# Own row fetched by one gather, biases summed on TensorE, light tiles first, lists reloaded in two transfers

## The diff under test

A node's query, key, value and x now stand in one HBM row of four parts. One gather per tile brings them into a ring buffer (a duo of its own, scored as one slot), ScalarE copies x out of it, and neighbours are gathered as half rows. The lists leave out the node itself, so the slots per tile go from 256 to 231 in all; the first phase takes it out of the candidates by one more match-and-replace per tile. In the last layer the own rows are stored by place and loaded without an index. The two bias rows are split into three bfloat16 parts each, and a matmul of three rows of ones adds them into PSUM. Tiles go in the order of `PAIR_ORDER`, and the sort computes places in that order, so the lists come back in two transfers. The ring has 22 buffers.

```diff
-SLOTS = (24, 15, 14, 13, 12, 12, 11, 11, 11, 10, 10, 10, 9, 9, 9, 9, 8, 8, 8, 7, 7, 7, 6, 6, 5, 5)
-RING = 18
+SLOTS = (24, 14, 13, 12, 11, 11, 10, 10, 10, 9, 9, 9, 8, 8, 8, 8, 7, 7, 7, 6, 6, 6, 5, 5, 4, 4)
+PAIR_ORDER = (12, 11, 10, 9, 8, 7, 0, 6, 5, 4, 3, 2, 1)
+RING = 22
...
-    block_at = [t // 2 if t % 2 == 0 else T - 1 - t // 2 for t in range(T)]
+    block_at = [b for k in PAIR_ORDER for b in (T - 1 - k, k)]
-    duos = [-(-c // 2) for c in slots]
+    duos = [1 + -(-c // 2) for c in slots]
...
# the first phase: the lists without the node itself
+                    dve.match_replace(out=cand[:, 1, :], in_to_replace=self_no[:, t, :], in_values=cand[:, 0, :], imm_value=0.0).then_inc(
+                        vec.sem, vec.one())
...
# the end of the sort: the place by the order of the tiles
+                    dve.tensor_scalar(block_i[:, 0, :], place_i[:], 7, None, ALU.logical_shift_right).then_inc(vec.sem, vec.one())
+                    dve.tensor_copy(block_f[:, 0, :], block_i[:, 0, :]).then_inc(vec.sem, vec.one())
+                    dve.tensor_tensor(above[:, :, 0:T - 1], ..., ALU.is_equal).then_inc(vec.sem, vec.one())
+                    dve.tensor_tensor(above[:, :, 0:T - 1], ..., ALU.mult).then_inc(vec.sem, vec.one())
+                    dve.tensor_reduce(block_f[:, 1, :], above[:, :, 0:T - 1], AX_X, ALU.add).then_inc(vec.sem, vec.one())
+                    dve.tensor_tensor(block_f[:, 0, :], block_f[:, 1, :], place_f[:], ALU.add).then_inc(vec.sem, vec.one())
+                    dve.tensor_scalar(place_i[:], block_f[:, 0, :], float(...), None, ALU.add).then_inc(S["placed"], 1)
...
# the lists come back (SP; the second half is issued by ScalarE)
-                for t in range(T):
-                    b = block_at[t]
-                    sync.dma_start(rec_at[:, t, :], lists_d[b * P:(b + 1) * P, :]).then_inc(S["reloaded_0"], 16)
+                sync.dma_start(rec_at[:, 0:PAIRS, :], lists_d[0:PAIRS * P, :].rearrange("(t p) c -> p t c", p=P)).then_inc(S["reloaded_0"], 16)
...
# a transformer layer, SP
+                    weights_landed(sync)
+                    sync.wait_ge(S["bias_parts"], L + 1)
+                    for k, part in enumerate((bias_hi, bias_mid, bias_lo)):
+                        for i in range(2):
+                            sync.dma_start(bias_3[k:k + 1, :, i * D:(i + 1) * D], part[0:1, :, :]).then_inc(S["bias_moved"], 16)
...
# TensorE: the projection, and in the same way the last matmuls of the feed-forward
+                            pe.wait_ge(S["bias_moved"], 96 * (L + 1))
+                            pe.matmul(ps_w[:, 0, :], ones_3[:], bias_3[:, 0, :], start=True, stop=False)
                             for i in range(2):
                                 for k in range(KD):
                                     m = pe.matmul(ps_w[:, 0, i * D:(i + 1) * D], attT[:, k, i * P:(i + 1) * P], w_proj[:, k, :],
-                                                  start=(k == 0), stop=(k == KD - 1))
+                                                  start=False, stop=(i == 1 and k == KD - 1))
...
# ScalarE
                             if kind == "softmax":
+                                if L < 2:
+                                    own_landed(act, t)
+                                    act.activation(x[:, t, :], own_duo(t)[:, 3 * D:4 * D], ACT.Copy).then_inc(S["x_copied"], 1)
                                 weigh(t)
...
# VectorE
-                            dve.wait_ge(S["xb"], G0 + g + 1)
-                            dve.tensor_tensor(xp, ps_w[:, 0, :].rearrange("p (i n) -> p i n", i=2), xb[:, b],
-                                              ALU.add).then_inc(S["w0_free"], 1)
+                            if L < 2:
+                                dve.wait_ge(S["x_copied"], T0 + 2 * g + 2)
+                            dve.tensor_tensor(xp, ps_w[:, 0, :].rearrange("p (i n) -> p i n", i=2), xp, ALU.add).then_inc(S["w0_free"], 1)
...
# VectorE, ahead of its first step of a layer
+                    weights_landed(dve)
+                    dve.tensor_copy(bias_hi[:], rows[:]).then_inc(vec.sem, vec.one())
...
+                    dve.tensor_tensor(bias_lo[:], bias_rest[:], bias_mid[:], ALU.subtract).then_inc(S["bias_parts"], 1)
                     held = []
...
# GpSimd
+                        if j == 0 and L == 2:
+                            return
+                        ring_free(pool, t, j)
+                        if j == 0:
...
+                            pool.indirect_dma_start(own_duo(t), None, rows_d[table], bass.IndirectOffsetOnAxis(
+                                ap=ids[:, t:t + 1], axis=0)).then_inc(S[f"own_landed_{t % 4}"], 16)
+                            return
                         for i in range(width(t, j)):
-                            c = 2 * j + i
-                            pool.indirect_dma_start(ring[:, k % RING, i, :], None, kv_d[table], bass.IndirectOffsetOnAxis(
+                            c = 2 * (j - 1) + i
+                            pool.indirect_dma_start(ring[:, k % RING, i, :], None, halves_d[table], bass.IndirectOffsetOnAxis(
                                 ap=nbr_row[:, t, c:c + 1], axis=0)).then_inc(s_ring[k % RING], 16)
...
-                        if stage == "project":
-                            weights_landed(pool)
-                            if g >= 2:
-                                x2_ready(pool, g - 2)
-                            pool.tensor_tensor(xb[:, b], xp, row(0), ALU.add).then_inc(S["xb"], 1)
...
-                        elif stage == "norm":
-                            pool.wait_ge(S["w0_free"], uses.no("w0", phase, "project", g))
-                            pool.tensor_tensor(xb[:, b], xp, row(1), ALU.add).then_inc(S["xb2"], 1)
```

More of the change, by code:

```diff
@@ L99, in graph_layers @@
     GW = 3 * GH + 1
-    kv_d = [nc.dram_tensor(f"kv_rows_{i}", [NP, 2 * D], F32).ap() for i in range(2)]
+    rows_d = [nc.dram_tensor(f"node_rows_{i}", [NP, 4 * D], F32).ap() for i in range(2)]
+    halves_d = [r.rearrange("n (a c) -> (n a) c", a=2) for r in rows_d]
+    own_d = nc.dram_tensor("own_rows_by_place", [NP, 3 * D], F32).ap()
+    q_d = nc.dram_tensor("queries_by_place", [NP, D], F32).ap()
     adjT_d = nc.dram_tensor("adj_transposed", [T, P, NP], F8).ap()
@@ L378, in graph_layers @@
             NG = len(GROUPS)
-            N_CONST = 13 + sum(c < NB for c in slots)
+            N_CONST = 16 + sum(c < NB for c in slots)
             plan = schedule("first", [(2 * g + o, stage, g) for g in range(PAIRS) for o, stage in
@@ L392, in first_sync @@
                 load_adjacency(2)
+                every = adj_d.rearrange("a b -> (a b)")[0:NP * NP:NP + 1]
+                with nc.allow_non_contiguous_dma(reason="one number per node, once"):
+                    sync.dma_start(diag_i[:], every.rearrange("(t p) -> p t", p=P)).then_inc(S["diagonal"], 16)
                 for t in range(T + 4):
@@ L552, in sort_by_degree @@
                     dve.wait_ge(vec.sem, vec.n)
-                    dve.tensor_scalar(place_i[:], place_f[:], -1.0, None, ALU.add).then_inc(S["placed"], 1)
+                    dve.tensor_scalar(place_i[:], place_f[:], -1.0, None, ALU.add).then_inc(vec.sem, vec.one())
+                    by = lambda v: v.unsqueeze(2).to_broadcast([P, T, T])
+                    dve.wait_ge(vec.sem, vec.n)
+                    dve.tensor_scalar(block_i[:, 0, :], place_i[:], 7, None, ALU.logical_shift_right).then_inc(vec.sem, vec.one())
@@ new lines, in sort_by_degree @@
+                    dve.wait_ge(vec.sem, vec.n)
+                    dve.tensor_reduce(block_f[:, 1, :], above[:, :, 0:T - 1], AX_X, ALU.add).then_inc(vec.sem, vec.one())
+                    dve.wait_ge(vec.sem, vec.n)
+                    dve.tensor_tensor(block_f[:, 0, :], block_f[:, 1, :], place_f[:], ALU.add).then_inc(vec.sem, vec.one())
+                    dve.wait_ge(vec.sem, vec.n)
+                    dve.tensor_scalar(place_i[:], block_f[:, 0, :], float(P * (block_at.index(T - 1) - (T - 1)) - 1), None,
+                                      ALU.add).then_inc(S["placed"], 1)
@@ L555, in lists_by_place @@
                 def lists_by_place():
                     dve.wait_ge(S["counts_kept"], T)
-                    dve.tensor_tensor(over[:, :, 0], true_n[:], found_n[:], ALU.not_equal)
-                    dve.wait_ge(S["reloaded_0"], 16 * T)
-                    dve.tensor_scalar(nbr_row[:], rec_at[:, :, 1:REC], -1.0, 0.0, ALU.add, ALU.max)
+                    dve.wait_ge(S["diagonal"], 16)
+                    dve.tensor_copy(diag[:], diag_i[:]).then_inc(vec.sem, vec.one())
+                    dve.wait_ge(vec.sem, vec.n)
@@ new lines, in lists_by_place @@
+                    dve.tensor_tensor(true_n[:], true_n[:], diag[:], ALU.subtract).then_inc(vec.sem, vec.one())
+                    dve.wait_ge(vec.sem, vec.n)
+                    dve.tensor_tensor(over[:, :, 0], true_n[:], found_n[:], ALU.not_equal)
+                    dve.wait_ge(S["reloaded_0"], 16)
```

(90 more changed lines are left out.)

157 lines of the change are left out of this document (93 added, 64 removed).

## The program it belongs to

```python
# adj: 3327 x 3327, about 0.24% ones, and ones on the diagonal
def _L0_gnn_ref(x, adj, w_qkv, w_proj, b_proj, w1, b1, w2, b2, g1, be1, g2, be2):
    qkv = layer_norm(x, g1, be1) @ w_qkv            # 8 heads of 32
    q, k, v = (qkv[:, 0], qkv[:, 1], qkv[:, 2])
    scores = jnp.einsum('nhd,mhd->hnm', q, k) * SCALE
    scores = jnp.where(adj != 0, scores, -jnp.inf)
    out = jnp.einsum('hnm,mhd->nhd', softmax(scores), v).reshape(n, 256)
    x = x + out @ w_proj + b_proj
    h2 = layer_norm(x, g2, be2)
    return x + gelu(h2 @ w1 + b1) @ w2 + b2         # w1: 256 x 1024
def _L1_gnn_ref(x, adj, Wt, bt, Wa, ba, Wp, bp, gamma, beta):
    h = x @ Wt.T + bt                               # 64 wide
    s = leaky_relu(h @ Wa.T + ba, 0.2)
    w = softmax(where(adj > 0, s, -9e15), axis=1)
    y = x + (w @ h) @ Wp.T + bp
    return gamma * (y - mean(y)) / sqrt(var(y) + eps) + beta
x = L0(x); x = L1(x); x = L2(x); x = L3(x)          # L2, L3 have the form of L0
```

## Where the time went without the edit

| | before |
|---|---|
| median time of three runs | 2242.3 us (2237.75 to 2244.86) |
| profiled execution, its own time | 2243.88 us |
| span in its profile | 2242.1 us |
| mean granted TensorE clock | 0.814 of full speed |
| TensorE matmul busy | 1466.2 us (65%) |
| VectorE busy | 1562.1 us (70%) |
| GpSimd busy | 1343.1 us (60%) |
| ScalarE busy | 685.1 us (31%) |
| first transformer layer: first gather | at about 433 us |
| busy from 560 to 880 us (320 us, first layer): PE, DVE, POOL | 246.72, 261.26, 250.28 us |
| busy from 1330 to 1640 us (310 us, second layer): PE, DVE, POOL | 256.27, 243.54, 235.12 us |

### Its profile

How to read it: one execution, slowest core, us unless ns; L and a number is a source line. 1 busy time by engine, 2 the same in 40 slices (tenths; PEclk the granted TensorE clock), 3 DMA queues, 4 the chain that set the end, 5 groups by cost and what they waited for, 6 DMA issues and landing times. The chain is left out here.

```text
span 2242.1 us, 22575 instructions
## 1 busy us (share of the span) xinstructions
PE 1466.2 (65%) x7000; PEld 1091.7 (49%) x7000; DVE 1562.1 (70%) x3592; ACT 685.1 (31%) x1171; POOL 1343.1 (60%) x1320
## 2 busy tenths in 40 slices
PE   3656653015788777739961588887886167887786
PEld 2333332004566566637730366665664045665565
DVE  6999996157778978327635787877750497878881
ACT  6555551002233233212320224334332012332331
POOL 7444443466777787104447777777721676777751
PEclk9666666556899999869985689999998578898998
DMA  8555531285556555044438655556510764555530
GB/s 322 197 199 193 195 146 62 58 246 154 160 164 180 163 172 153 9 145 135 169 129 251 181 149 160 173 161 174 165 34 27 221 179 135 165 169 149 168 111 15
DMA packets 115354, 344.06 MB, mean 153 GB/s; under 512 B 23088, under 2 KB 34064, under 8 KB 111888
## 3 DMA queue, kind: packets, MB, share of 16 engines
q0 software_dynamic: 71008, 229.83, 35.3%
q1 hardware_dynamic: 40672, 109.16, 13.8%
q10 hardware_dynamic: 3536, 3.41, 0.5%
HBM read 289.18 MB, written 53.15 MB: 153 GB/s over the span
## 5 line engine op out<-in xcount | busy, mean ns | idle before, releaser
L1188 POOL DMA_INDIRECT gathered_edges<-kv_rows,neighbour_rows x768 | 766.1, 998 | 250.0 <-issue 218.1
L929 PE MATMUL ps_a<-gathered_edges,identity_f 128*128 128x256 f32 x810 | 307.0, 484 | 485.3 <-DVE gathered_edges L1100 467.1
L929 PEld LDWEIGHTS ps_a<-gathered_edges,identity_f 128*128 128x128 f32 x810 | 159.1, 225 | 583.9 <-DVE gathered_edges L1100 567.5
L1053 DVE TENSOR_TENSOR query_times_key<-gathered_edges,x_and_queries 128x512 f32<-128x512 f32 (+1 forms) x405 | 265.7, 660 | 141.2 <-DMA gathered_edges<-kv_rows,neighbour_rows 140.1
L961 PE MATMUL ps_w<-ff_input_transposed,w_and_w 128*128 128x256 f32 x1248 | 313.8, 409 | 5.8 <-ACT ff_input_transposed L278 5.7
L296 PE MATMUL ps_o<-w_qkv,qkv_input_transposed 128*128 128x512 f32 (+1 forms) x624 | 281.9, 597 | 21.8 <-issue 20.5
L971 PE MATMUL ps_o<-w_and_w,ff_hidden 128*128 128x256 f32 x1248 | 293.6, 388 | 1.8 <-ACT kv_to_store L320 1.7
L961 PEld LDWEIGHTS ps_w<-ff_input_transposed,w_and_w 128*128 128x128 f32 x1248 | 257.5, 209 | 53.6 <-ACT ff_input_transposed L278 13.9
L1091 DVE TENSOR_TENSOR gathered_edges<-gathered_edges,ps_q 128x512 f32<-128x512 f32 (+1 forms) x405 | 262.4, 648 | 4.5 <-ACT ps_q L1001 3.2
L971 PEld LDWEIGHTS ps_o<-w_and_w,ff_hidden 128*128 128x128 f32 x1248 | 242.4, 195 | 37.8 <-issue 3.3
L1059 DVE TENSOR_REDUCE edge_scores<-query_times_key 128x16 f32<-128x512 f32 (+1 forms) x405 | 258.8, 643 | 2.0
(11 more groups left out here) (145 smaller groups left out, 2042.5 us busy)
## 6 DMA issues: line engine op xcount, KB each, us to landing
adj_rows<-adj_in SPq DMA_DIRECT2D x26, 1664.0 KB, 7.4
kv_rows<-kv_to_store SPq DMA_DIRECT2D x52, 256.0 KB, 2.1
x_and_query_rows<-x_and_queries SPq DMA_DIRECT2D x52, 256.0 KB, 2.4
gathered_edges<-kv_rows,neighbour_rows POOLq DMA_INDIRECT x768, 3.7
adj_transposed_in<-adj_transposed SPq DMA_DIRECT2D x26, 416.0 KB, 3.3
w_and_w<-L_w SPq DMA_DIRECT2D x6, 1024.0 KB, 13.8
adj_transposed<-adj_transposed_tile SPq DMA_DIRECT2D x13, 416.0 KB, 5.1
adj_transposed<-x_plus_bias SPq DMA_DIRECT2D x13, 416.0 KB, 5.1
```

The source lines that it names most:

```text
L929: pe.matmul(ps_a[:, 0:D], identf[:], ring[:, k % RING, 0, D:2 * D], start=(j == 0), stop=(j == duos[t] - 1)).then_inc(S["spread"], 1)
L1053: dve.tensor_tensor(prod[:, k % 2, 0:n, :], ring[:, k % RING, 0:n, 0:D], q, ALU.mult).then_inc(S["product"], 1)
L1188: pool.indirect_dma_start(ring[:, k % RING, i, :], None, kv_d[table], bass.IndirectOffsetOnAxis(ap=nbr_row[:, t, c:c + 1], axis=0)).then_i ...
```

## Timing with the edit

Faster: a run takes 3.6% less time than it did.

The changed kernel takes 2159.28 us (median of four runs, 2152.69 to 2166.94) against 2240.98 us for the kernel before in the same comparison: a ratio of 0.9636, 95% interval 0.9597 to 0.9675, or about 82 us less. Its profiled execution has a span of 2154.2 us, 87.9 us less than the span before.

A forecast was written before the change was run, and what follows sets the result against it. It took VectorE's waits to bound the transformer layers: for gathered rows at their start, then for GpSimd's bias sums and TensorE's projection. Terms -65, -45, +20, +9, +4, -9, +8 took 2242 to 2164 us; predicted 2160, range 2085 to 2220.

The forecast's parts named there:

- GpSimd would lose about 32 us of gathers per layer: Transformer layers: 25 neighbour gathers fewer per layer and the query fetch made the own-row gather free about 32 us on GpSimd.
- The slower outcome that the forecast named, about 2290 us: TensorE already sets the pace; extra matmuls, late start and longer prologue show, freed GpSimd time buys nothing; chance 0.08 slower.
- Light tiles first: half of the gather waits, -65: Start of transformer layers: weighting can begin after 8 slots, saving half of VectorE's 140.1 us of gather waits, -65 us.
- VectorE waits for the weights first: +8: Transformer layers: VectorE now waits for the layer's weights before it scores, costing 8 us.
- The bias waits vanish, and TensorE ends last in half: -45: Steady stretch: VectorE's 92.9 us of bias-sum waits vanish, but TensorE's projection then ends last in about half, -45 us.
- VectorE's work stays: Transformer layers: VectorE has 257 slots for 256, as fewer pairs and more singles; no term in the sum.
- TensorE's extra matmuls: +20: Transformer layers: 12 more spread matmuls per layer and 26 bias matmuls on TensorE, part of which shows, +20 us.
- the 0.4 us forecast: Transformer layers, TensorE: estimated time of each bias matmul, by the width of the rows.
- The first phase was forecast at +4: Before the first layer: match-and-replace about +9, longer sort +4, two list transfers for 26 giving back -9 us.
- half of the forecast 9: Before the first layer: one more match-and-replace per tile on a serial VectorE chain costs about +9 us.
- near its term: Before the first layer: the longer sort costs about +4 us.
- near the forecast 9 too: Before the first layer: two list transfers for 26 (12.19 us of issue) give back -9 us.

## Looking back

### Why the prediction was right in its time and wrong in its reasons

The forecast was 2160 us in a range of 2085 to 2220; the time was 2159.28 us. The sum came out because misses in it cancelled, so that it came so near is luck. Point by point:

**The main cause had no term of its own.** The forecast said that GpSimd would lose about 32 us of gathers per layer, and then gave this no part of the sum. The fewer gathers on GpSimd are the main cause of the gain: with the order of the tiles and the place of the biases both put back, so that little but the merged own-row gathers was left of the change, the kernel took 2171.66 us (ratio 0.9653, that is 77 us less), as much as the whole change. When one idle gather per tile was given back to GpSimd in that kernel, 78 in all and near the old count, it took 2227.07 us: 55 of the 77 us were gone. What gathers on GpSimd cost here is the time that they take in its in-order program. Before, the trace showed no gather late in the steady stretch of the first layer (no wait of VectorE for rows between 560 and 880 us), so GpSimd looked like an engine that kept up. But of these 320 us it was busy for 250.28 us and spent 58.8 us on handing gathers to its queue, 0.3 us each; it waited for VectorE only 7.5 us, against 29.3 us with the merged gathers and 8.0 us with the idle ones added. Its small bias additions stood in line behind the gathers, and VectorE waited for them: 92.9 us in all before, 11.0 us with fewer gathers and 67.6 us with the idle ones added. About 22 us of the 77 are not taken back by the idle gathers; the ring of 22 buffers, the fewer pairs and the 3.9 us won ahead of the first layer are possible shares, not tried one by one.

The slower outcome that the forecast named, about 2290 us, had the freed GpSimd time buy nothing. It did not come: TensorE's work and the wait at the head of a layer did grow, but the freed time was the largest gain.

**"Light tiles first: half of the gather waits, -65" was mis-sized, and in the changed kernel it was void.** On the kernel before, the new order alone gave 34 us (ratio 0.9857), and the waits for gathered rows fell only from 140.1 to 121.8 us. In the changed kernel, putting the old order back cost nothing (2160.14 us against 2159.28): VectorE begins each layer only when the weights have landed, and by then the first tiles' rows are there in either order. With the biases on GpSimd, where VectorE does not wait for weights at the head of a layer, the same order was worth about 24 us (ratio 0.9547 with it, 0.9653 without).

**"VectorE waits for the weights first: +8" was far too small.** The trace shows 115.5 us of it in three layers (32.0, 40.1 and 43.4 us). Moving the bias split and its wait to the third tile brought the kernel to 2125.62 us (ratio 0.9467), so the wait costs about 38 us. In VectorE's idle time it takes back nearly all that the waits for rows lost: these fell from 140.1 to 11.3 us, and 115.5 us of waits for weights came in their place.

**"The bias waits vanish, and TensorE ends last in half: -45" had the right balance of waits and the wrong cause.** VectorE's 92.9 us of waits for GpSimd's bias sums went, and its wait for the projection rose from 60.3 to 100.3 us, a net of -53. But the waits go without moving the biases: with the sums back on GpSimd and the rest of the change kept, only 12.5 us of them remain, and the kernel takes 2144.86 us, 0.9% of the time less than with the biases on TensorE. Moving them paid only once the wait at the head was moved too (2125.62 us).

**"VectorE's work stays" held only as a balance.** With the merged gathers alone VectorE's busy time rose from 1562.1 to 1588.2 us, 8 us of it ahead of the layers. With the biases on TensorE it was 1548.9 us, against 1592.5 us with the sums put back on GpSimd and the rest of the change kept: beside GpSimd's bias sums VectorE's own operations take longer, as the last section shows. How much of these 44 us lies on the path was not tried by itself.

**"TensorE's extra matmuls: +20" stays open.** The 78 bias matmuls had a median of 384 ns each, near the 0.4 us forecast, the spread matmuls rose from 307.0 to 323.3 us, and TensorE's busy time from 1466.2 to 1498.6 us. How much of that lies on the path was not tried either.

**The first phase was forecast at +4 and gave -3.9 us.** The extra match-and-replace put the start of the sort 4.7 us later (367.7 for 363.0 us), half of the forecast 9; the longer sort cost about 3.5 us, near its term; and the lists come back sooner, near the forecast 9 too: VectorE's wait for them fell from 47.9 to 38.1 us. Another 2.6 us was won between the lists' arrival and the first gather, for which the forecast had no term.

### What to carry to other kernels

An engine that issues transfers without pause can be a limit even where nothing waits for what it fetches: look for the small operations that stand behind its issues, and for who waits for those. Before moving such an operation to another engine, try thinning out what stands in front of it; here that alone took the wait from 92.9 to 11.0 us. And a setup step at the head of an in-order program makes the whole engine wait for its input: put it behind work that does not need it. Here moving it from the head of the layer to the third tile was worth 38 us.

### What the runs showed of the hardware

VectorE's addition of two gathered values, both from SBUF, had a mean of 494 ns and a longest of 2.19 us in the kernel before, where GpSimd did the bias sums in the transformer layers. Without them, in the changed kernel, the mean is 423 ns and the longest 493 ns; with them put back, 503 ns and 2.16 us. Here are the two groups from the trace of the changed kernel and from that with the biases on GpSimd (shortest, median and longest in ns):

```profile
L1225 DVE TENSOR_TENSOR gathered_edges<-gathered_edges x330: 386/425/493, 470.8 to 2101.8; 128x256 f32<-128x256 f32 x165
```

```profile
L1216 DVE TENSOR_TENSOR gathered_edges<-gathered_edges x330: 389/425/2156, 456.8 to 2097.4; 128x256 f32<-128x256 f32 x165
```

With the sums put back, 19 of these additions and 16 of the products of keys and query, whose two operands lie in SBUF too, took longer than 0.8 us, and each of the 35 overlapped a bias sum on GpSimd; in the changed kernel none took so long. The multiplication just ahead of the addition, which reads one operand from PSUM, has a longest of 690 and 689 ns in the two, so in these traces only forms with two SBUF operands are held up. The Trainium skill, on the page "SBUF — State Buffer" (section "SBUF: two separate sides"), says that VectorE and GpSimd hold a shared pair of ports as an exclusive lock, and that a VectorE operation with two SBUF inputs takes part in it beside a GpSimd operation that reads SBUF; the two traces agree with that.

Also, a gather's span on GpSimd (median 946 ns) does not tell when its data is there: the median from issue to landing is 3.8 us. By the Trainium skill, page "Perfetto Trace Analysis" (section "DMA Instruction — SWDGE (GPSIMD)"), the profiled end of such a transfer is the end of writing its descriptors, and these two numbers agree with it.
